# Query bias carried by a row of the query weights, and other places in VectorE's queue for the adds of gathered expert rows

**Trace summary.** How to read it: one execution, slowest core, us unless ns; L and a number is a source line. 1 busy time by engine, 2 the same in 40 slices (tenths; PEclk the granted TensorE clock), 3 DMA queues, 4 the chain that set the end, 5 groups by cost and what they waited for, 6 DMA issues and landing times. The chain is left out here.

```text
span 1874.2 us, 49686 instructions
## 1 busy us (share of the span) xinstructions
PE 1696.9 (91%) x19217; PEld 1312.7 (70%) x19217; DVE 1402.9 (75%) x3128; ACT 1081.9 (58%) x2347; POOL 1116.8 (60%) x1006
## 2 busy tenths in 40 slices
PE   3699999999999999999977789999998999999997
PEld 3477777776777777777756767777776777767775
DVE  8677777777677777777644458888888888888885
ACT  2566666666666666666622255665655655666554
POOL 1256666767767676676720047666666666666653
PEclk8799999999999999999977689999999999999998
DMA  9377767666656656557557657777778778877775
GB/s 372 104 152 130 128 108 133 125 121 109 115 87 101 102 98 95 100 97 125 99 120 217 181 103 137 124 128 127 151 131 143 126 144 133 134 125 125 151 119 110
DMA packets 686658, 245.04 MB, mean 131 GB/s; under 512 B 637456, under 2 KB 674721, under 8 KB 685536
## 3 DMA queue, kind: packets, MB, share of 16 engines
q1 hardware_dynamic: 657472, 197.83, 59.2%
q0 software_dynamic: 18432, 33.64, 7.1%
q10 hardware_dynamic: 10528, 10.49, 1.7%
HBM read 57.11 MB, written 50.46 MB: 57 GB/s over the span
## 5 line engine op out<-in xcount | busy, mean ns | idle before, releaser
L485 POOL TENSOR_TENSOR prob<-prob 128x128 f16<-128x128 f32 (+7 forms) x512 | 652.5, 1279 | 636.5 <-ACT prob L874 630.0
L867 ACT ACTIVATE prob<-prob,nmax 128x128 f32<-128x128 f32 (+7 forms) x512 | 396.8, 775 | 598.4 <-DVE prob L1312 552.3
L708 PE MATMUL ps_s<-kT,qT 128*128 128x512 f16 (+3 forms) x2304 | 460.0, 327 | 4.4 <-DVE prob L1312 4.3
L723 PE MATMUL ps_o<-probT,vh 128*128 128x256 f16 (+1 forms) x3840 | 427.4, 265 | 3.4 <-DMA probT<-prob 3.4
L1312 DVE TENSOR_SCALAR_CACHE_REDUCE prob<-ps_s,neg_scale 128x128 f32<-128x128 f32 (+7 forms) x512 | 412.1, 809 | 11.3 <-PE ps_s L710 7.4
L723 PEld LDWEIGHTS ps_o<-probT,vh 128*128 128x128 f16 x3840 | 368.3, 99 | 49.4 <-issue 5.2
L874 ACT CAST prob<-prob 128x128 f16<-128x128 f32 (+7 forms) x512 | 341.4, 667 | 2.6 <-DMA probT<-prob 0.3
L708 PEld LDWEIGHTS ps_s<-kT,qT 128*128 128x128 f16 x2304 | 201.5, 98 | 144.7 <-issue 4.5
L737 PE MATMUL ps_y<-wo,oT 128*128 128x256 f16 x1536 | 211.6, 274 | 58.1 <-DVE oT L1327 55.8
L1341 DVE SCALAR_TENSOR_TENSOR resid<-ps_y,yscale,resid 128x256 f32<-128x256 f32 x512 | 223.1, 477 | 15.0 <-PE ps_y L737 5.3
L525 POOL DMA_INDIRECT got<-expert_out,slot_idx x192 | 196.2, 1022 | 32.5 <-issue 28.5
(11 more groups left out here) (182 smaller groups left out, 1661.0 us busy)
## 6 DMA issues: line engine op xcount, KB each, us to landing
dispatched<-zeros SPq DMA_DIRECT2D x16, 512.0 KB, 14.3
probT<-prob SPq DMA_TRANSPOSE x512
ex<-dispatched SPq DMA_DIRECT2D x16, 512.0 KB, 4.5
expert_out<-eo ACTq DMA_DIRECT2D x16, 512.0 KB, 3.7
eup<-in_L_ffn_w_up_dram SPq DMA_DIRECT2D x64, 64.0 KB, 2.1
dispatched<-xn,slot_idx POOLq DMA_INDIRECT x192
xn_columns<-xnth SPq DMA_DIRECT2D x24, 128.0 KB
got<-expert_out,slot_idx POOLq DMA_INDIRECT x192
```

The source lines that it names most:

```text
L485: pool.tensor_tensor(low_cols(j), prob_cols(j).rearrange("p (r k) -> p r k", k=P), high_cols(j), ALU.subtract).then_inc(p_low, 1)
L708: pe.matmul(s_cols(j, lo, hi), qT[:, u, a, j * P:(j + 1) * P], kT[:, u, c, lo:hi], start=(n == 0), stop=(n == 2 and hi < w))
L723: mm = pe.matmul(ps_o[:, lo:2 * P], vh[:, u, a, r * D:(r + 1) * D], probT[:, PT_AT[c] + 2 * r + s, lo:], start=(r + n == 0), stop=(r == 2 ...
L867: nc.scalar.activation(prob_cols(j), prob_cols(j), ACT.Exp, bias=nmax[:, j:j + 1], scale=-1.0, accum_out=rsum[:, i % 2, j:j + 1]).then_inc ...
```

**Old kernel.**

| what | before |
|---|---|
| time, median of 3 runs (lowest to highest) | 1869.17 us (1868.74 to 1877.19) |
| profiled execution: its time / its span | 1875.93 us / 1874.2 us |
| TensorE busy (share of the span) | 1696.9 us (91%) |
| VectorE busy | 1402.9 us (75%) |
| ScalarE busy | 1081.9 us (58%) |
| GpSimd busy | 1116.8 us (60%) |
| bias matmul, line 592, 128x512 | 128 times, 49.7 us busy, 388 ns mean |
| query projection, line 599, 128x64 | 6144 times, 206.8 us busy, 194 ns mean |
| `mix`, line 1352, 128x256 | 192 times, 184.4 us busy, 960 ns mean |
| GpSimd's subtract, line 485, 128x128 to 128x1024 | 512 times, 652.5 us busy, 1279 ns mean |

**Computes.**

```python
xn = _layernorm(x, axis=-1)              # (x - mean) / sqrt(var + 1e-5), no gain, no shift
q = (xn @ Wq + bq).reshape(b, h, t, dh)  # a reshape, no transpose: one head's block is 64 tokens x 2048 columns
k = (xn @ Wk + bk).reshape(b, t, h, dh).transpose(0, 2, 3, 1)
v = (xn @ Wv + bv).reshape(b, t, h, dh).transpose(0, 2, 1, 3)
weights = softmax(einsum(q, k) * scale + causal_mask)
attn = (weights @ v heads joined) @ Wo + bo
# mixture of experts on the same xn: 64 experts, top 6, capacity 128, plus a shared expert
routed = (y_ts.reshape(N, TOPK, C) * w[:, :, None]).sum(axis=1)   # six gathered rows per token
x = x + attn + (shared + routed)
```

**Patch.** The query bias matmul goes. Row 0 of the query weights is subtracted from all 256 rows, which leaves x Wq as it was because a normalised row sums to zero; row 0 is then zero, and the bias is put in its place. The moving operand of chunk 0 comes from a new tile `xq`, a copy of `xT` with row 0 set to one (high part) and zero (low part). The subtraction is a GpSimd instruction on 128 x 4096 float32 in the prologue, and the bias row comes by a DMA behind it. Each new batch loads `xq` by two more DMAs. In the second kind of turns, `mix` operations get other places in VectorE's queue.

```diff
@@ sync, prologue
             for n in (0, 1, 3, 2):
                 sp.dma_start(stg[n]..., views[n]).then_inc(wload[n], 16)
+                if n == 0:
+                    sp.dma_start(wq_row0, Wq[0:1, :].rearrange("a n -> (a n)").partition_broadcast(P)).then_inc(row0_in, 16)
...
-            sp.dma_start(resid[:, TB:2 * TB, :], x_v[:, TB:2 * TB, :]).then_inc(x_in[1], 16)
             sp.wait_ge(xn0_ready, TB)
             sp.dma_start(xn_d, xn0[:]).then_inc(xn0_stored, 16)
+            sp.wait_ge(xt0_low, 4)
+            sp.dma_start(xq[1:P, :, :], xT[1:P, :, 0, :]).then_inc(xq_in, 16)
+            sp.wait_ge(wq_shifted, 1)
+            sp.dma_start(resid[:, TB:2 * TB, :], x_v[:, TB:2 * TB, :]).then_inc(x_in[1], 16)
@@ sync, load_xT(b)
+                sp.dma_start(xq[1:P, :, 0:TPH], xnT_d[1:P, :, 0, b * T:b * T + TPH]).then_inc(xT_head, 16)
...
+                sp.dma_start(xq[1:P, :, TPH:], xnT_d[1:P, :, 0, b * T + TPH:(b + 1) * T]).then_inc(xT_in, 16)
@@ gpsimd, prologue
+            pool.memset(xq[0:1, 0, :], 1.0).then_inc(xq_ones, 1)
+            pool.memset(xq[0:1, 1, :], 0.0).then_inc(xq_ones, 1)
+            pool.wait_ge(wload[0], 16)
+            pool.wait_ge(row0_in, 16)
+            pool.wait_ge(wmax_step, 1)
+            w3 = stg[0].rearrange("p (k n) -> p k n", k=KC)
+            pool.tensor_tensor(w3, w3, wq_row0.unsqueeze(1).to_broadcast([P, KC, HD]), ALU.subtract).then_inc(wq_shifted, 1)
@@ tensor, project_q
-                pe.matmul(ps_t[:, half, :].rearrange("p (m t) -> p m t", t=TPH), bq_rows[:],
-                          bq_pick[:, ...].unsqueeze(2).to_broadcast([P, H // 2, TPH]), start=True, stop=False)
...
-                                           xT[:, c, k, h * TPH:(h + 1) * TPH], start=False, stop=(...))
+                                           (xT[:, c, k] if k else xq[:, c])[:, h * TPH:(h + 1) * TPH], start=(n + k == 0), stop=(n + k == 3))
@@ scalar, prologue
+            act.wait_ge(wq_shifted, 1)
+            act.dma_start(stg[0][0:1, 0:HD], bq.rearrange("(a n) -> a n", a=1)).then_inc(bq_in, 16)
...
+                if n == 0:
+                    act.wait_ge(bq_in, 16)
@@ vector, attention
-                            mix(..., NC * (i - 1) + (NC if j == TB - 1 else j // 2))
+                            mix(..., NC * (i - 1) + (1, 1, 1, 2, 2, 3, 3, 4)[j])
                     block_max(i, 0)
-                    mix_at(0)
...
                     low_k(i, 1)
                     if old:
                         invert_sums(i - 1)
-                    mix_at(1)
-                    if old:
                         scale_of_y(i - 1)
-                        add_y(i - 1, 0, mixed(1))
+                        add_y(i - 1, 0, mixed(-1))
                         low_o(i - 1, 1)
                     block_max(i, 1)
+                    mix_at(0)
+                    mix_at(1)
...
                     elif more:
                         low_q(i + 1, 0)
+                    mix_at(2)
+                    if more and not swap:
                         low_q(i + 1, 1)
...
-                    mix_at(2)
                     block_max(i, 2)
-                    mix_at(3)
                     if old:
                         low_o(i - 1, 2)
-                        add_y(i - 1, 1, mixed(3))
+                        add_y(i - 1, 1, mixed(2))
                     block_max(i, 3)
+                    mix_at(3)
                     mix_at(4)
...
                     block_max(i, 4)
-                    mix_at(5)
                     if old:
-                        add_y(i - 1, 2, mixed(5))
+                        add_y(i - 1, 2, mixed(4))
                         low_o(i - 1, 3)
                     block_max(i, 5)
+                    mix_at(5)
                     mix_at(6)
```

More of the change, by code:

```diff
@@ L78, in causal_attention_with_moe @@
         bkT = sb("bkT", [P, H])
-        bq_rows = sb("bq_rows", [P, D], F16)
-        bq_pick = sb("bq_pick", [P, H], F16)
         scales = sb("scales", [P, 4])
@@ L148, in causal_attention_with_moe @@
         spare = sb("spare", [P, 1792])
+        xq = sb("xq", [P, 2, T], F16)
         ps_s = ctx.enter_context(nc.psum_tensor("ps_s", [P, 2, 2 * 512], F32))
@@ L212, in causal_attention_with_moe @@
         q_done = sem("q_done")
-        bq_step = sem("bq_step")
+        row0_in = sem("row0_in")
+        wq_shifted = sem("wq_shifted")
+        bq_in = sem("bq_in")
+        xq_ones = sem("xq_ones")
+        xq_in = sem("xq_in")
         q_high = sem("q_high")
@@ L276, in causal_attention_with_moe @@
         stg = [t[:] for t in stg] + [resid[:, 2 * TB:, :].rearrange("p t c -> p (t c)")]
+        wq_row0 = resid[:, TB:2 * TB, :].rearrange("p t c -> p (t c)")
         tmp = ExitStack()
@@ L346, in _ @@
             sp.wait_ge(bias_zero, 1)
-            for n, b in enumerate((bq, bq, bk, bv)):
+            for n, b in ((0, bq), (2, bk), (3, bv)):
                 sp.dma_start(bias_rows[32 * n:32 * n + H, :], b.rearrange("(m d) -> m d", d=D)).then_inc(bias_in, 16)
@@ L455, in _ @@
             pool.memset(bias_rows[:], 0.0).then_inc(bias_zero, 1)
-            pool.memset(bq_rows[:], 0.0).then_inc(bq_step, 1)
             pool.memset(zeros[:], 0.0).then_inc(const_ready, 1)
@@ L556, in _ @@
             pe.wait_ge(const_ready, 5)
-            pe.wait_ge(bias_in, 64)
+            pe.wait_ge(bias_in, 48)
             pe.transpose(ps_o[:, 0:P], bias_rows[:], ident[:]).then_inc(bias_done, 1)
@@ L577, in project_q @@
                 elif h == 0 and half == 0:
-                    pe.wait_ge(xT_head, 32 * (i // H))
+                    pe.wait_ge(xT_head, 48 * (i // H))
                 if not fresh:
@@ L589, in project_q @@
                 if i == 0 and half == 0:
-                    pe.wait_ge(bq_step, 3)
-                    pe.wait_ge(bias_taken, 2)
-                pe.matmul(ps_t[:, half, :].rearrange("p (m t) -> p m t", t=TPH), bq_rows[:],
-                          bq_pick[:, half * (H // 2):(half + 1) * (H // 2)].unsqueeze(2).to_broadcast([P, H // 2, TPH]),
-                          start=True, stop=False)
+                    pe.wait_ge(xq_in, 16)
+                    pe.wait_ge(xq_ones, 2)
                 for m in range(half * (H // 2), (half + 1) * (H // 2)):
@@ L599, in project_q @@
                             mm = pe.matmul(ps_t[:, half, col:col + TPH], wq[:, a, k, m * D:(m + 1) * D],
-                                           xT[:, c, k, h * TPH:(h + 1) * TPH], start=False, stop=(n + k == 3 and m % (H // 2) == H // 2 - 1))
+                                           (xT[:, c, k] if k else xq[:, c])[:, h * TPH:(h + 1) * TPH], start=(n + k == 0), stop=(n + k == 3))
                 mm.then_inc(q_done, 1)
@@ L607, in project_k @@
                 elif h == 0 and half == 0:
-                    pe.wait_ge(xT_in, 32 * (i // H))
+                    pe.wait_ge(xT_in, 48 * (i // H))
                 if fresh or h == 0:
@@ L1150, in bank_scales @@
                     wstep(V.tensor_scalar(neg_scale[:], logit_scale[:], -SCALE, None, ALU.mult))
[L1151 to L1155, removed]
                     wstep(V.tensor_scalar(bkT[:], bkT[:], scales[:, 1:2], None, ALU.mult))
@@ L1175, in _ @@
             V.tensor_copy(bkT[:], ps_o[:, 64:64 + H]).then_inc(bias_taken, 1)
-            V.tensor_tensor(bq_pick[:], ident[:, 0:H], ident[:, 32:32 + H], ALU.add).then_inc(bias_taken, 1)
-            dve.wait_ge(bias_taken, 2)
+            dve.wait_ge(bias_taken, 1)
             V.tensor_reduce(biasmax[:, 0:1], ps_o[:, 0:H], AX.X, ALU.max, apply_absolute_value=True).then_inc(wmax_step, 1)
@@ L1369, in mix_at @@
                         if mixing and 0 <= n < NT * (TOPK + 1):
-                            mix(n // (TOPK + 1), n % (TOPK + 1), NC * (i - 1) + (NC if j == TB - 1 else j // 2))
+                            mix(n // (TOPK + 1), n % (TOPK + 1), NC * (i - 1) + (1, 1, 1, 2, 2, 3, 3, 4)[j])
                     def mixed(j):
```

**Effect.** New time over old: 0.9981, so close to no change.

The changed kernel takes 1870.65 us (median; 1868.93 to 1877.11), the kernel before 1875.62 us in the same set of executions (1868.74 to 1878.25). The ratio is 0.9981 with a 95% interval of 0.9972 to 0.9990: faster by 0.2%, which is within the 0.5% that counts as no change. The profiled execution has a span of 1868.0 us against 1874.2 us.

The account below looks back on a forecast made before the run. The prediction took TensorE to bound both kinds of turns. From 1869 us it took off 24 us for bias matmuls and 22 us for moved adds and added 5 us of costs: 1828 us, range 1810 to 1847 us.

Parts of the forecast that it names:

- the bias matmuls: TensorE's queue: removing 128 bias matmuls of 0.22 us each, 28 us all on the path, was to save about 24 us.
- the adds: VectorE's queue, mixing turns: moving `mix` operations from ahead of `low_k` and `low_o` was to return 22 of 44 us waits.
- 5 us of costs: Prologue and batch changes: 3 us for the subtraction and broadcast load, plus 2 us for added loads.
- All four terms: Whole kernel: gains of 24 us (bias matmuls) and 22 us (adds), costs of 3 us (prologue) and 2 us (batch loads).
- The loads of the ones-row tile: Three batch changes: the added loads into `xq` were charged 2 us.
- The prologue: Before turn 0: GpSimd's 9 us subtraction nearly all hides; 3 us charged for it and the broadcast load.
- the forecast's premise: Both kinds of turns: TensorE bounds them, busy 290.69 of 300 us without mixing and 277.91 us in the mixing turns.
- the expectation that half of the gain would reappear: Mixing turns: of 44 us of waits, 22 us return; the rest reappears behind later places, VectorE's work being unchanged.
- the forecast's way to a slower kernel: Moved adds delay later maxima, waits fill TensorE's gap, prologue grows 15 us: about 1884 us; slower by over 0.5%: 0.03.

**Why the forecast was wrong.**

The forecast was 1828 us (1810 to 1847): 24 us from the bias matmuls and 22 us from the adds, less 5 us of costs. The time is 1870.65 us against 1875.62 us (the sum started from 1869 us, the median of the first three executions). All four terms were mis-sized: a gain of 54 us from the adds, more than twice what was forecast, met a cost of about the same size that was charged at 2 us. That the time hardly changed is a coincidence of the two.

**The loads of the ones-row tile: the step that failed most, and the main cause of the outcome.** They were charged 2 us at three batch changes. The turns that hold a batch change took 142.9 us together where they had taken 86.5 us, so they cost 56 us. The tile is loaded by transfers of rows 1 to 127, and such a transfer is not shared out: in the trace its 254 pieces (127 rows, high and low part) start one behind another, 83 ns apart (median) for pieces of 2048 bytes in the prologue and about 75 ns apart for those of 1920 bytes at a batch change, 19 us for the latter. The two neighbouring loads of 128 rows, with 512 such pieces together, were through in about 4 us. The Trainium skill, "DMA: Bandwidth & Descriptors", section "Why a DMA increments its semaphore by 16 and not by 1", says that a transfer runs on the largest number of engines up to 16 that divides the outermost size, and names 127 partitions as a case of one engine; the trace agrees, with 83 ns from the start of one piece to the next where a piece itself took 87 ns (median). With each such transfer cut into 112 and 15 rows, same bytes, same queue, same order, the changed kernel took 1816.5 us: 54 us came back, the three turns took 94.8 us, and the waits for the tile at the batch changes fell from 59.6 to 16.1 us.

**The prologue: charged 3 us, measured 9.6 us** by the start of turn 0 (of the first head's first row maximum). The subtraction took 8.8 us and hid behind the weights' maxima, as forecast. But the load of 127 rows held TensorE's first projection until 56.8 us, where it had begun at 41.3 us; with the transfer cut in two it began at 45.5 us. And GpSimd's all-reduce, which sits behind the subtraction in its queue, began 5.0 us after its operand was ready, where it had begun 0.1 us after; the scaling of the weights began 4.65 us late. With the transfers cut in two, turn 0 still began 4.2 us late, which is about this second part.

**The bias matmuls: 24 us expected, 4 to 7 us measured.** The size of one (0.22 us) was right; that all of it lies on the path was not. With the matmuls taken out and nothing put in their place the kernel took 1815.1 us, and with them 1818.7 us, both with the adds in their new places; by the ratios to the kernel before, 0.9675 and 0.9714, the difference is 7 us, with intervals that touch. TensorE was busy 97% of the time from 300 to 600 us, and the forecast took that for a saving of nearly the full length. But in the same turn it needs `kT`, the keys that VectorE finishes, between the two halves of the query projection. The half behind that point starts 0.06 us after `kT` is written, with and without the matmul ahead of it, and a later product in the turn waits for the next `kT`, 0.59 us in the turn that was read instead of 0.29 us. Turns 17 to 30, which have no batch change and no adds, took 25.89 us either way. So the forecast's premise, that TensorE bounds both kinds of turns, held only in part: here what TensorE saves ahead of a wait comes back as the wait. In the changed kernel the same turns took 25.71 us; those 0.18 us go along with a pause of 0.26 us on VectorE that is gone in every second turn, and their cause is not shown.

**The adds of expert rows: 22 us expected, 54 us measured.** Alone, in the kernel before, the new places gave 1818.7 us, and a turn with adds went from 25.70 to 23.61 us (mean of turns 49 to 62). The forecast read from TensorE's waits that adds stood ahead of `kT` and of `oT`, the head's output, halved the 44 us of these waits, and took an add at its mean of 960 ns. Few adds take that: of 192 adds of 128 x 256, 119 took under 0.6 us, mostly 0.48 us, 24 up to 1.1 us, and 49 took 1.8 us or more, up to two in a turn. The two read in the timeline started while GpSimd's subtraction ran, or with it, and ended just behind it. The Trainium skill, "SBUF — State Buffer", section "Who interferes with whom", says that a VectorE instruction with two SBUF inputs contends with a GpSimd instruction that reads SBUF, that the shared ports are an exclusive lock, and that issue order decides who blocks; the trace agrees, with 1.98 us behind a subtraction that started 0.44 us earlier, against 0.48 us. Moving one add to an earlier place, where it starts ahead of that subtraction, gave 1839.4 us, 37 us of the 54, although two adds then stood ahead of `kT`. So the expectation that half of the gain would reappear, since VectorE's work stays the same, failed on its ground: VectorE's time for the 192 adds went from 184.4 to 151.5 us in the changed kernel. Nor did the moved adds hold up later work as the forecast's way to a slower kernel had it: TensorE's waits for `oT` between 1160 and 1800 us, 29.9 us before, are gone.

The outcome is thus a gain of 54 us from the adds' places, met by about 50 us that the bias row costs on top of them (by the ratios to the kernel before, 0.9981 against 0.9714), and cutting its 127-row loads in two brought back 54 us. With the adds in their old places the bias row alone cost 63 us (1935.4 us): these turns with adds took 25.69 us against 25.70 us, so there its removed matmuls bought nothing.

What stays open: why the batch changes still wait 16 us with the transfers cut in two, some 6 us more than for the batch loads of the kernel that has only the new places of the adds (10.1 us), as the 15-row piece and the added issues in SyncE's queue were not tried apart; which of the other moves of adds bring the 17 us that moving one add left; and the pause of 0.26 us.

**What to carry to other kernels.**

Look at the first dimension of every new transfer before its bytes: taking one row out of 128 made a half-megabyte load last five times as long as two loads of that size beside it. A mean that is twice what most executions take can hide two kinds of them; look for the long ones in the timeline and at what the other engine does at that moment. And a matmul ahead of a wait is worth only what is left after the wait: compare the end of what is awaited with the start of what follows before you count the matmul as saved.

**What the runs showed of the hardware that was not expected.**

- A transfer of 127 rows holds up what is issued behind it. In the changed kernel SyncE's queue shows, at a batch change, the issues of the loads and of the transposes behind them (the last line is the first of the three transposes alone, in ns):

```profile
475.11 0.68 SPq L393 DMA_DIRECT2D xq<-xn_columns  x1
475.84 2.70 SPq L395 DMA_DIRECT2D xT<-xn_columns  x2
478.58 0.63 SPq L396 DMA_DIRECT2D xq<-xn_columns  x1
479.25 22.87 SPq L406 DMA_TRANSPOSE probT<-prob  x3
...
L406 SPq DMA_TRANSPOSE probT<-prob x1: 17023/17023/17023, 479.3 to 479.3; - x1
```

  The first transpose behind the other two batch changes took 16.7 and 16.5 us to issue; with the transfers cut in two it took 1.24 us at this batch change. In the prologue the issue of the load of `resid` behind the 127-row one, line 367, took 18.66 us, and 0.51 us with the transfer cut in two.

- GpSimd's first all-reduce had 5.49 us of idle time ahead of it in which it waited for nothing that the profile shows; the trace has the instruction MODIFY_POOL_CONFIG for that all-reduce only when the subtraction ahead of it has ended, at 27.9 us, where it stood at 5.2 us in the kernel before, long before the operand was ready. The Trainium skill, "GPSIMD Engine Reference", section "Instruction dispatch", gives about 6 us, measured from this instruction, for the code load at the first call to a freshly loaded kernel, with no instruction in the profile; the 5.49 us here agree. No run here moved the subtraction behind the all-reduce.

- An instruction of VectorE with two inputs in SBUF can take four times its time beside GpSimd: 0.48 us alone, 1.98 to 2.16 us when a subtraction of 896 or 1024 columns had started ahead of it or with it.
